# Projection tiles of batch 0 between the last gate/up units of an FFN block

**Profiler page.** The page is one execution under the profiler, slowest core; times in us unless marked ns, Lnnn a source line. Parts: engine busy times, 40 slices in busy tenths (PEclk is TensorE's granted clock), DMA queues, the critical chain, the costliest instruction groups (busy, mean ns, idle before and its releaser), DMA issues.

```text
span 132.0 us, 2322 instructions
## 1 busy us (share of the span) xinstructions
PE 121.1 (92%) x774; PEld 103.9 (79%) x774; DVE 102.9 (78%) x247; ACT 80.6 (61%) x195; POOL 54.6 (41%) x67
## 2 busy tenths in 40 slices
PE   6999999799879999999999699999759999999990
PEld 6998787688676899899989478876448887999990
DVE  0273749799989999999988899699997889655442
ACT  3010696662595869999999639889549984600000
POOL 4030090075400794862325932457540773850000
PEclk9999599999996799999999999999999999999999
DMA  1999968100000000000000000000000000002222
GB/s 30 305 367 402 411 248 263 50 0 0 0 5 0 0 2 0 0 7 0 0 2 0 5 0 0 0 2 0 0 0 5 0 0 0 0 5 79 79 79 79
DMA packets 3543, 8.01 MB, mean 61 GB/s; under 512 B 326, under 2 KB 844, under 8 KB 3532
## 3 DMA queue, kind: packets, MB, share of 16 engines
q1 hardware_dynamic: 3532, 7.87, 16.6%
HBM read 6.82 MB, written 1.05 MB: 60 GB/s over the span
## 4 chain that ended last, share of the span: by engine, by line
PE 45%; DVE 32%; issue 9%; ACT 9%; POOL 3%; DVEq 0%; ACTq 0%; POOLq 0%
PE bank L1172 12%; PE bank L1134 11%; DVE quant L741 6%; PE bank L943 4%; PE bank L1032 4%; DVE diff L751 3%; DVE bank L678 3%; PE bank L965 3%; DVE diff L753 3%; DVE z L672 2%; DVE bank L875 2%; PE bank L952 2%; PE bank L1081 2%; DVE glo L881 2%; ACT h L461 2%
## 5 line engine op out<-in xcount | busy, mean ns | idle before, releaser
L1134 PE MATMUL bank<-hhi,wguT 128*128 128x512 f32 x64 | 26.1, 407 | 2.3 <-POOL hlo L417 1.2
L440 POOL TENSOR_TENSOR acc<-acc,sq 128x512 f32<-128x512 f32 x14 | 19.1, 1363 | 17.1 <-ACT sq L601 17.1
L1134 PE MATMUL bank<-hlo,wguT 128*128 128x512 f32 x64 | 25.3, 396 | 0.0
L1134 PEld LDWEIGHTS bank<-hhi,wguT 128*128 128x128 f32 x64 | 12.0, 188 | 6.9 <-DVE glo L881 2.9
L1172 PE MATMUL bank<-wprT,ghi 128*128 128x256 f32 x64 | 15.9, 290 | 0.0
L1172 PE MATMUL bank<-wprT,glo 128*128 128x256 f32 x64 | 15.4, 283 | 0.0
L417 POOL TENSOR_TENSOR hlo<-h,hhi 128x512 fp32r<-128x512 f32 x6 | 8.8, 1467 | 15.6 <-ACT hhi L466 15.5
L1134 PEld LDWEIGHTS bank<-hlo,wguT 128*128 128x128 f32 x64 | 12.0, 188 | 2.5
L875 DVE TENSOR_TENSOR bank<-bank,sg 128x512 f32<-128x512 f32 x16 | 11.1, 691 | 2.2 <-PE bank L1134 1.3
L588 ACT ACTIVATE sg<-bank 128x512 f32<-128x512 f32 x16 | 9.8, 615 | 4.8 <-PE bank L1134 4.8
L1172 PEld LDWEIGHTS bank<-wprT,glo 128*128 128x128 f32 x64 | 12.3, 192 | 0.2 <-issue 0.2
(11 more groups left out here) (134 smaller groups left out, 319.1 us busy)
## 6 DMA issues: line engine op xcount, KB each, us to landing
raw<-in_L_ffn_w_gate_up SPq DMA_DIRECT2D x4, 512.0 KB, 8.5
x<-in_L_attn_hidden_states SPq DMA_DIRECT2D x4, 256.0 KB, 5.2
raw<-in_L_ffn_w_proj SPq DMA_DIRECT2D x2, 512.0 KB, 3.9
out<-x SPq DMA_DIRECT2D x4, 256.0 KB, 2.0
wmod<-in_L_wmod SPq DMA_DIRECT2D x1, 768.0 KB, 8.9
wqkv<-in_L_attn_w_qkv SPq DMA_DIRECT2D x1, 512.0 KB, 3.2
wmod<-in_L_wmod SPq DMA_DIRECT2D x1, 512.0 KB, 5.6
wout<-in_L_attn_w_out SPq DMA_DIRECT2D x1, 256.0 KB, 5.6
```

The costliest lines, as they stand in the source:

```text
L440: ins = pool.tensor_tensor(acc[:, b, :], acc[:, b, :], sq[:, u % NSQ, :], ALU.add)
L1134: ins = pe.matmul(ps[:, :], wguT[:, c, dc, t, :], half[:, dc, b, :], start=(dc == 0 and h == 0), stop=(dc == DC - 1 and h == 1))
```

**Timings so far.**

- median of 3 runs: 134.62 us (134.25 to 135.23)
- the profiled execution's own time: 133.89 us
- its span: 132.0 us
- TensorE (PE) busy: 121.1 us, 92%
- VectorE (DVE) busy: 102.9 us, 78%
- ScalarE (ACT) busy: 80.6 us, 61%
- GpSimd (POOL) busy: 54.6 us, 41%
- chain that ended last: PE 45%, DVE 32%, issue 9%, ACT 9%, POOL 3%

**Computes.**

```python
h = _layernorm(x) * (1 + cb) + sb
gu = einsum('bsd,hd->bsh', h, ternary_quant(w_gate_up))     # 2 * 1024 rows
gate, up = split(gu, 2)
g = silu(gate) * up
hn = g * rsqrt(mean(g * g, axis=-1) + eps)
out = x + gb * einsum('bsh,dh->bsd', hn, ternary_quant(w_proj))
```

**Patch.** Tiles Y0, Y1, Y2 and Y3, of batch 0, are issued on TensorE after units 11, 12, 13 and 15, and not after all units. The column sums for batch 0's mean square (ms 0) move from behind unit 14 to behind unit 10, and the spread of gb over the partitions (gbB) from behind unit 15 to behind unit 9. VectorE makes gate(GB) and the diagonals in its step GB_AFTER_HIDDEN - 2, which goes from 13 to 7, and reads a Y tile two steps after the unit that it follows. Y tiles take other banks. The sums for batch 1 come after Y4 on TensorE and are read after Y3's reading on VectorE.

```diff
--- before.py
+++ after.py
@@ -73,8 +73,9 @@
 W_T_AFTER_HIDDEN = [1, 9]
 Z2T_AFTER = 6
 Z2T_AFTER_HIDDEN = 2
-MS0_AFTER = 14
-GB_AFTER_HIDDEN = 15
+MS0_AFTER = 10
+Y_AFTER = {11: 0, 12: 1, 13: 2, 15: 3}
+GB_AFTER_HIDDEN = 9
 
 QUANT_AT = [[(2, 2), (2, 3)], [(2, 4), (2, 5), (2, 6)], [(3, 0), (3, 1)], [(3, 2), (3, 3)],
             [(3, 4), (3, 5), (3, 6)], [], [(4, 0), (4, 1)], [(4, 2), (4, 3), (4, 4)], [(4, 5), (4, 6)]]
@@ -91,7 +92,7 @@
 
 
 UP_BANKS = (2, 3, 7)
-Y_BANKS = (6, 0, 1, 3)
+Y_BANKS = (6, 4, 6, 4, 0, 1, 3, 2)
 NSQ = 3
 
 _ORDER = [
@@ -121,9 +122,11 @@
         _ORDER.append(("ms", 0, 5))
     if _u == GB_AFTER_HIDDEN:
         _ORDER.append(("gbB", 4))
-for _n in range(NT):
-    _ORDER.append(("Y", _n, Y_BANKS[_n % len(Y_BANKS)]))
-    if _n == 1:
+    if _u in Y_AFTER:
+        _ORDER.append(("Y", Y_AFTER[_u], Y_BANKS[Y_AFTER[_u]]))
+for _n in range(TB, NT):
+    _ORDER.append(("Y", _n, Y_BANKS[_n]))
+    if _n == TB:
         _ORDER.append(("ms", 1, 5))
 USES, BEFORE, _last = {}, {}, {}
 for _u in _ORDER:
@@ -886,6 +889,18 @@
                 dve.tensor_scalar(msq[:, b * TB:b * TB + TB], ps[:, 0:TB], 1.0 / HID, RMS_EPS,
                                   ALU.mult, ALU.add).then_inc(s_msq, 1)
 
+            def output(n):
+                b = n // TB
+                ps = written(dve, "Y", n)
+                if n % TB == 0:
+                    dve.wait_ge(s_rms, b + 1)
+                if n == 0:
+                    dve.wait_ge(s_B, 3)
+                dve.scalar_tensor_tensor(y[:, n % 2, :], ps[:, 0:D], rms[:, n:n + 1], gbB[:, b, :],
+                                         ALU.mult, ALU.mult).then_inc(s_y, 1)
+                dve.wait_ge(s_y, n + 1)
+                dve.tensor_tensor(x[:, n, :], x[:, n, :], y[:, n % 2, :], ALU.add).then_inc(s_out, 1)
+
             product(0)
             normalise2(NT - 2)
             normalise2(NT - 1)
@@ -909,19 +924,12 @@
                     diagonals(diag, modc[:, GB, :, :])
                 if u == MS0_AFTER + 1:
                     mean_squares(0)
-            for n in range(NT):
-                b = n // TB
-                ps = written(dve, "Y", n)
-                if n % TB == 0:
-                    dve.wait_ge(s_rms, b + 1)
-                if n == 0:
-                    dve.wait_ge(s_B, 3)
-                dve.scalar_tensor_tensor(y[:, n % 2, :], ps[:, 0:D], rms[:, n:n + 1], gbB[:, b, :],
-                                         ALU.mult, ALU.mult).then_inc(s_y, 1)
-                if n == 1:
+                if u - 2 in Y_AFTER:
+                    output(Y_AFTER[u - 2])
+            for n in range(TB - 1, NT):
+                output(n)
+                if n == TB - 1:
                     mean_squares(1)
-                dve.wait_ge(s_y, n + 1)
-                dve.tensor_tensor(x[:, n, :], x[:, n, :], y[:, n % 2, :], ALU.add).then_inc(s_out, 1)
 
 
         @block.tensor
@@ -1146,6 +1154,19 @@
                                     start=True, stop=True)
                 done(ins, "ms", b)
 
+            def projected(n):
+                b, i = n // TB, n % TB
+                if n == 0:
+                    pe.wait_ge(s_wT, 2 * NCH)
+                if i == 0:
+                    pe.wait_ge(s_glo, last_of[b] + 1)
+                ps = take("Y", n)
+                for ht in range(HT):
+                    for h, half in enumerate((ghi, glo)):
+                        ins = pe.matmul(ps[:, 0:D], half[:, b, ht, i * P:(i + 1) * P], wprT[:, ht, :],
+                                        start=(ht == 0 and h == 0), stop=(ht == HT - 1 and h == 1))
+                done(ins, "Y", n)
+
             for u, (c, b, t) in enumerate(HIDDEN):
                 if t == 0:
                     if b == 0:
@@ -1161,18 +1182,11 @@
                     squares(0)
                 if u == GB_AFTER_HIDDEN:
                     spread("gbB", diag, 3)
-            pe.wait_ge(s_wT, 2 * NCH)
-            for n in range(NT):
-                b, i = n // TB, n % TB
-                if i == 0:
-                    pe.wait_ge(s_glo, last_of[b] + 1)
-                ps = take("Y", n)
-                for ht in range(HT):
-                    for h, half in enumerate((ghi, glo)):
-                        ins = pe.matmul(ps[:, 0:D], half[:, b, ht, i * P:(i + 1) * P], wprT[:, ht, :],
-                                        start=(ht == 0 and h == 0), stop=(ht == HT - 1 and h == 1))
-                done(ins, "Y", n)
-                if n == 1:
+                if u in Y_AFTER:
+                    projected(Y_AFTER[u])
+            for n in range(TB, NT):
+                projected(n)
+                if n == TB:
                     squares(1)
```

**Effect.** The edit cost 8.3% of the run time.

The changed kernel takes 145.45 us (144.44 to 146.56), the kernel before in the same session 134.78 us: ratio 1.083, 95% interval 1.077 to 1.089. The sign was forecast, the size was not: +10.7 us in place of +6.7.

What follows compares the result with a forecast made beforehand. The prediction took TensorE to bound the stretch the change touches and added three new waits: 134.6 + 4.0 + 1.9 + 1.1 = 141.6 us, taken as 141.3 for possible overlap, range 139.0 to 142.8.

Steps and rivals of the forecast that it cites:

- The sign: Whole kernel: slower by over 1% with chance 0.94, within 1% 0.04, faster by over 1% 0.02.
- TensorE bounds the stretch and the change can give nothing: From 98.0 to 128.6 us TensorE is busy 30.32 of 30.60 us; the change removes or shortens no matmul.
- First wait: Before the spread of gb: TensorE waits for ScalarE's first wprT copy out of bank 4, 4.0 us new idle time.
- VectorE's gate and diagonals: On VectorE in front of product 8: making the gate and diagonals takes 2.75 us, delaying ScalarE's copies.
- Second wait: After unit 13: projection tile 2 waits for bank 6, whose tile 0 reader stands behind VectorE's work, 1.9 us.
- Third wait: After unit 15: only tile 3 covers the 3.0 us chain to its lower half; a tile is 1.92, wait 1.1 us.
- The sum: waits only, at an unchanged clock: Whole kernel: 134.6 + 4.0 + 1.9 + 1.1 = 141.6 us, taken as 141.3 for a little overlap.
- The rival by which the time would not rise: Bank 4 freed early, readers hidden behind matmuls, TensorE dense: 134.6 us; chance 0.04 within 1%, 0.02 faster.

**Why the direction was right and the size wrong.**

The forecast was 141.3 us, the measured outcome 145.45, +10.7 us over 134.78. Main cause: the new order makes TensorE, which had been busy 30.32 of 30.60 us to its last matmul, wait three times, 6.43 us in all, and twice its clock falls to half behind such a wait, which costs 3.65 us more. With the first two waits taken away, the third cut to 0.80 us and the projection tiles left between the units, the kernel took 135.35 us.

- **TensorE bounds the stretch and the change can give nothing.** Right. Even with the waits removed or cut the new order was no faster than the old (ratio 1.007). There was no idle time to fill.
- **First wait, the spread of gb (the two matmuls that copy gb to all partitions) for the bank that ScalarE is still copying.** The mechanism was right: with the early spread alone put into the kernel before, TensorE waited 2.72 us for that bank and the kernel took 138.73 us, 1.032 times the kernel before. The size was not: 4.0 us forecast, 2.72 measured. The mis-sized term is VectorE's gate and diagonals, taken as 2.75 us from rows in which the diagonals ran beside a sum of GpSimd's; at the new place GpSimd was idle and they took 1.58 us, which is 1.17 of the 1.28 us too much.
- **Second wait, projection tile 2 for the bank of tile 0.** Right: 1.9 us forecast, 1.84 measured; with tile 2 in a free bank the wait vanished and the kernel took 140.45 us, 1.043 times the kernel before in place of 1.083.
- **Third wait, tile 4 for the last unit's lower half.** Right in mechanism, small in size: 1.1 us forecast, 1.87 measured. VectorE's add of tile 2 stands in this chain and took 1.37 us beside GpSimd's sum, against 0.42 alone. With that reading put behind the last unit's lower half, the wait was 0.80 us and the kernel took 143.36 us, 1.066 times the kernel before.
- **The sum: waits only, at an unchanged clock.** This is the step that failed. The forecast added 4.0, 1.9 and 1.1, 7.0 us, where the waits came to 6.43. That is close by luck: one wait was put 1.28 us too long, another 0.77 us too short. The measured waits alone would have given 134.78 + 6.43 = 141.2 us. The forecast priced all work behind the waits at the granted clock of 1.00 that the row before had. The profile after shows a clock of 0.54 from 102.0 to 105.4 us and of 0.57 from 118.8 to 122.6 us, at the lower level of 1.2 GHz for most of both, each right behind a wait; the spread and unit 10 lost 1.89 us, tile 2 and unit 14 1.76. When TensorE did 18 needless matmuls during the first two waits, with what ends the waits unmoved, the clock stayed at 1.00, the kernel took 1.054 times the kernel before in place of 1.083, and the time from the last step of the quantisation to the reading of the last tile was 3.09 us shorter than in the changed kernel (39.49 against 42.58). So idleness brought this part of the loss, not the order or the load.

The Trainium skill's page "TensorE: Matmul & The Clock Gate", section "What's actually happening", says that activity releases a throttle and that the engine's clock follows how busy it has been; the trace agrees, with 0.54 and 0.57 behind the waits and 1.00 with the waits filled. The third wait, 1.87 us, was followed by 1.00 all the same.

The rival by which the time would not rise, that the bank is freed early and TensorE stays dense, did not come about: all three waits stand in the chain that ended last.

**What to carry to other kernels.**

Where one engine is already dense to the end, moving its work forward can only cost; list first what idle time there is to fill, then the wait of every moved use: for its bank's last reader, and for where that reader stands in its own engine's order. On TensorE, add to every new wait of some 2 us a chance of up to as much again at half clock: here two waits of three brought it, and 3.65 us came on top of 6.43. A duration read beside a busy GpSimd (diagonals 1.87 us) is not the duration elsewhere (0.88 us), in either direction.

**What the hardware showed that was not expected.**

- A wait of about the same length can be followed by half clock or not. That of 1.84 us ending at 118.80 was, that of 1.87 us ending at 130.25 in the same execution was not (1.00 from 130.2 to 139.0 us), and in the run with tile 2 in a free bank the clock had already fallen at about 98 us, behind waits of 0.88 and 1.09 us that the kernel before has as well without a fall. Over the traces it went by place: the second wait brought half clock in all three kernels in which TensorE was idle through it (1.84 to 1.85 us), the third in none of the four that hold it at full length (1.87 to 1.89 us). So it is not the length alone. What decides it was not settled.
- What a wait costs beyond itself varies as well: the same first wait of 2.72 us cost 1.89 us more in the changed kernel, and about 2.7 us more with the early spread alone.
- When the clock falls while the engine is idle, the part spent idle costs nothing: with the early spread alone, a row of 7.00 us at 0.52 held 5.29 us of work and cost 2.72 us beside the wait, by difference.
- VectorE's add of 0.42 us took 1.36 or 1.37 in the four kernels in which it started inside GpSimd's sum, and so lengthened a wait of TensorE by about 0.95 us (an estimate, 1.37 less 0.42), two engines away.
